# Attention with near key blocks transposed and far key blocks computed already transposed

## The edit

A group of rows is now a half unit h: 4 heads times 4 query blocks, 16 rows, and all 64 halves are written out without a loop. The maximum goes on over all 1024 keys, but its sum is written to SBUF (`tot`), and the exponential by ScalarE that is then transposed reads only the key blocks within two of the query's (3 to 5 of 8). For the other key blocks, once the 16 maxima of a half are known, they are turned, split in three bf16 pieces by GpSimd, sent by way of DRAM into three more rows of the contraction (`qs[120:123]`, against ones), and a second score matmul with keys and queries exchanged gives those blocks transposed with the maximum subtracted; the exponential writes them straight to the operand of the value product (`far_t`). The sums come from the column of ones in `vs`: the product's row 16 of each head is brought over 32 partitions, inverted, sent to DRAM and broadcast back by DMA. The value product covers up to 512 query columns in one matmul. The copies out of PSUM are split as before between ScalarE (`pa`) and VectorE (`pb`), by block lists. The scores' PSUM buffers are now free after the maximum; the buffers of the gated bias are 2 instead of 4. The removed code is that of the listing above; the added code, with loads, stores and semaphore declarations left out, is:

```diff
@@ shape_constants and layer @@
+    ind[24:27] = 1
...
+    neg_d = dram("neg_d", [2, 3, 16, P], BF16)
+    rc_d = dram("rc_d", [2, 4, N // 2], F32)
...
@@ attend @@
+NU = HQ * B
+NR = 16
+NH = 2 * NU
+NX = NH * NR
+NEAR_A = (((0, 1), (0, 1), (0, 1, 2), (1, 2, 3)), ((4, 5, 6), (4, 5, 6), (4, 5), (5, 6)))
+NEAR_B = (((2,), (2, 3), (3, 4), (5, 4)), ((2, 3), (7, 3), (6, 7), (7,)))
+NEAR_AV = (((1, 0, 4), (2, 0, 2), (2, 2, 2), (0, 0, 3), (3, 1, 3), (4, 2, 2), (5, 3, 1)),
+       ((6, 0, 4), (5, 0, 2), (5, 2, 2), (7, 1, 3), (4, 0, 3), (3, 0, 2), (2, 0, 1)))
+FAR = ((((6, 0, 4),), ((7, 0, 4),), ((5, 0, 3), (3, 0, 1)), ((4, 0, 2), (0, 3, 1))),
+       (((1, 0, 4),), ((0, 0, 4),), ((2, 1, 3), (4, 3, 1)), ((3, 2, 2), (7, 0, 1))))
+NF = 4 * len(FAR[0])
+FAR_AV = (((0, 6, 0, 2, 0), (0, 6, 2, 2, 2), (1, 7, 0, 2, 0), (1, 7, 2, 2, 2), (2, 5, 0, 3, 0), (2, 3, 0, 1, 3), (3, 4, 0, 2, 0), (3, 0, 3, 1, 2)),
+      ((0, 1, 0, 2, 0), (0, 1, 2, 2, 2), (1, 0, 0, 2, 0), (1, 0, 2, 2, 2), (2, 2, 1, 3, 0), (2, 4, 3, 1, 3), (3, 3, 2, 2, 0), (3, 7, 0, 1, 2)))
+NEAR_N = len(NEAR_AV[0])
+AV_N = NEAR_N + len(FAR_AV[0])
+FAR_AT, AV_AT, RAW_AT, INV_AT, END_AT = 6, 10, 25, 29, 35
+assert REACH <= 2 * P and NF == NR and AV_N < NR
...
+def place(s, j, c):
+    if s == 0:
+    return 4 * j + c if j < 4 else 14 + c if j == 4 else 3
+    return 4 * (j - 4) + c if j >= 4 else 16 + c if j == 3 else 3
...
+    NG, NFB = 2, 3
...
+    tot = [sb(f"tot{k}", [P, N]) for k in range(2)]
         sc = es.enter_context(nc.psum_tensor("sc", [P, 2, N], F32))
+    pa = es.enter_context(nc.psum_tensor("pa", [P, 4, P], F32))
+    pb = es.enter_context(nc.psum_tensor("pb", [P, 4, P], F32))
+    fb = es.enter_context(nc.psum_tensor("fb", [P, 512], F32))
+    po = es.enter_context(nc.psum_tensor("po", [P, 512], F32))
...
         # sync
+        def place_neg(h):
+            k, s = h // 2 % 2, h % 2
+            sp.wait_ge(neg_split, h + 1)
+            sp.dma_start(neg_d[h % 2].rearrange("c r n -> r c n"), nparts[:]).then_inc(neg_out, 16)
+            sp.wait_ge(neg_out, (h + 1) * 16)
+            sp.dma_start(qs[k][120:123, :, s * 512:(s + 1) * 512], neg_d[h % 2].rearrange("c (h i) n -> c h (i n)", h=4)).then_inc(neg_in, 16)
+        def sums_out(h):
+            sp.wait_ge(raw_done, h + 1)
+            for hh in range(4):
+                sp.dma_start(sums[32 * hh:32 * hh + 32, :], raw[32 * hh + D:32 * hh + D + 1, :].rearrange("p (q r) -> p q r", r=NR)).then_inc(sums_in, 16)
+        def recips_out(h):
+            sp.wait_ge(recip_done, h + 1)
+            sp.dma_start(rc_d[h % 2].rearrange("h (q r) -> (h q) r", r=NR), rsum[:]).then_inc(rc_out, 16)
+        def recips_in(h):
+            sp.wait_ge(rc_out, (h + 1) * 16)
+            if h >= 1:
+                sp.wait_ge(ot_done, h)
+            for hh in range(4):
+                sp.dma_start(rcb[32 * hh:32 * hh + 32, :], rc_d[h % 2, hh:hh + 1, :].to_broadcast([32, 512])).then_inc(rcb_in, 16)
...
         # gpsimd
+        def gated(x):
+            u, h, r = where(x)
+            i, hh = block_of(x)
+            if x % 32 == 0:
+                pool.wait_ge(qk_in[u % 2], (u // 2 + 1) * QK)
+            if x % (B * 32) == 0:
+                pool.wait_ge(slab_in, (u // B + 1) * 16)
+            if x >= NG:
+                pool.wait_ge(max_done, x - NG + 1)
+            pool.tensor_scalar(gbias[x % NG][:, SIDE:SIDE + BAND], slab[:, hh, :], gs[u % 2][:, i, hh:hh + 1], 1.0,
+                               ALU.mult, ALU.mult).then_inc(gbias_done, 1)
+        def split_neg(h):
+            pool.wait_ge(neg_read, h + 1)
+            if h >= 1:
+                pool.wait_ge(neg_out, h * 16)
+            pool.tensor_copy(nparts[:, 0, :], nfull[:]).then_inc(neg_step, 1)
+            pool.wait_ge(neg_step, 3 * h + 1)
+            pool.tensor_tensor(nrest[:], nfull[:], nparts[:, 0, :], ALU.subtract).then_inc(neg_step, 1)
+            pool.wait_ge(neg_step, 3 * h + 2)
+            pool.tensor_copy(nparts[:, 1, :], nrest[:]).then_inc(neg_step, 1)
+            pool.wait_ge(neg_step, 3 * h + 3)
+            pool.tensor_tensor(nparts[:, 2, :], nrest[:], nparts[:, 1, :], ALU.subtract).then_inc(neg_split, 1)
...
         # tensor
+        def scores(x):
+            u, h, r = where(x)
+            i, hh = block_of(x)
+            if x % 32 == 0:
+                pe.wait_ge(qk_in[u % 2], (u // 2 + 1) * QK)
+            if x >= 2:
+                pe.wait_ge(max_done, x - 1)
+            for c in range(2):
+                mm = pe.matmul(sc[:, x % 2, c * 512:(c + 1) * 512], qs[u % 2][0:120, hh, i * P:(i + 1) * P],
+                               ks[u % 2][0:120, hh, c * 512:(c + 1) * 512], start=True, stop=True)
+            mm.then_inc(scores_done, 1)
+        def turn(x):
+            u, h, r = where(x)
+            i, hh = block_of(x)
+            lo = max(i - 2, 0)
+            pe.wait_ge(near_done, x + 1)
+            if x >= 1:
+                pe.wait_ge(copied_a, x)
+            for c, j in enumerate(NEAR_A[h % 2][i % 4]):
+                mm = pe.transpose(pa[:, c, :], probs[x % 2][:, (j - lo) * P:(j - lo + 1) * P], ident[:])
+            mm.then_inc(turned_a, 1)
+            if x >= 1:
+                pe.wait_ge(copied_b, x)
+            if r == 0 and h >= 1:
+                pe.wait_ge(neg_read, h)
+            if r == NR - 1:
+                turn_neg(h)
+            for c, j in enumerate(NEAR_B[h % 2][i % 4]):
+                mm = pe.transpose(pb[:, c, :], probs[x % 2][:, (j - lo) * P:(j - lo + 1) * P], ident[:])
+            mm.then_inc(turned_b, 1)
+        def turn_neg(h):
+            pe.wait_ge(max_done, (h + 1) * NR)
+            pe.transpose(pb[0:NR, 2, :], negm[h % 2][:], ident[:]).then_inc(neg_turned, 1)
+        def far(h, t):
+            s, f, hh, k = h % 2, t // 4, t % 4, h // 2 % 2
+            if t == 0:
+                pe.wait_ge(neg_in, (h + 1) * 16)
+            if h * NF + t >= 1:
+                pe.wait_ge(far_exp, h * NF + t)
+            c = 0
+            for j, q, n in FAR[s][f]:
+                i = 4 * s + q
+                mm = pe.matmul(fb[:, c:c + n * P], ks[k][0:123, hh, j * P:(j + 1) * P], qs[k][0:123, hh, i * P:(i + n) * P],
+                               start=True, stop=True)
+                c += n * P
+            mm.then_inc(far_done, 1)
+        def weigh(h, m):
+            s, k = h % 2, h // 2 % 2
+            if m == 0:
+                pe.wait_ge(copied_a, (h + 1) * NR)
+                pe.wait_ge(copied_b, (h + 1) * NR)
+                pe.wait_ge(v_in[k], (h // 4 + 1) * 16)
+                if h >= 1:
+                    pe.wait_ge(raw_done, h)
+            if m < NEAR_N:
+                j, q, n = NEAR_AV[s][m]
+                c = place(s, j, q)
+            else:
+                f, j, q, n, c = FAR_AV[s][m - NEAR_N]
+                pe.wait_ge(far_exp, h * NF + 4 * f + 4)
+            for hh in range(4):
+                if m < NEAR_N:
+                    of = near_t[h % 2][:, hh, c:c + n, :].rearrange("p c n -> p (c n)")
+                else:
+                    of = far_t[(4 * h + f) % NFB][:, hh, c * P:(c + n) * P]
+                mm = pe.matmul(po[32 * hh:32 * hh + 32, q * P:(q + n) * P], vs[k][:, j, 32 * hh:32 * hh + 32], of,
+                               start=m == 0, stop=m == AV_N - 1, skip_group_check=True)
+            mm.then_inc(weighed, 1)
+        scores(0)
+        scores(1)
+        for x in range(NX + NR + AV_AT + NR):
+            if x + 2 < NX:
+                scores(x + 2)
+            if 1 <= x <= NX:
+                turn(x - 1)
+            h, m = (x - NR - AV_AT) // NR, (x - NR - AV_AT) % NR
+            if 0 <= h < NH and m < AV_N:
+                weigh(h, m)
+            h, t = (x - NR - FAR_AT) // NR, (x - NR - FAR_AT) % NR
+            if 0 <= h < NH:
+                far(h, t)
...
         # vector
+        def bias_and_max(x):
+            u, h, r = where(x)
+            i, hh = block_of(x)
+            c = hh * 4 + i % 4
+            dve.wait_ge(gbias_done, x + 1)
+            dve.wait_ge(scores_done, x + 1)
+            if x == 0:
+                dve.wait_ge(consts_set, 8)
+            if x >= 2:
+                dve.wait_ge(near_done, x - 1)
+            if r == 0 and h >= 2:
+                dve.wait_ge(neg_turned, h - 1)
+            w = window(i)
+            dve.tensor_tensor_reduce(tot[x % 2][:], sc[:, x % 2, :], gbias[x % NG][:, w:w + N], -1.0, 3.0e38,
+                                     ALU.add, ALU.min, negm[h % 2][:, c:c + 1]).then_inc(max_done, 1)
+        def copy_b(x):
+            u, h, r = where(x)
+            i, hh = block_of(x)
+            s, q = h % 2, i % 4
+            dve.wait_ge(turned_b, x + 1)
+            if r == 0 and h >= 2:
+                dve.wait_ge(weighed, (h - 2) * AV_N + NEAR_N)
+            at = [place(s, j, q) for j in NEAR_B[s][q]]
+            step = at[1] - at[0] if len(at) > 1 else 1
```

(203 more changed lines are left out.)

119 lines of the change are left out of this document (11 added, 108 removed).

## The computation

```python
pos_bias = jnp.transpose(rel_embed[buckets], (2, 0, 1))
gates = jax.nn.sigmoid(proj)                       # from the token's own 16 features
gate_out = gate_a * (gate_b * gru_const - 1.0) + 2.0
scores = jnp.einsum('bhid,bhjd->bhij', q, k) * scale + gate_out * pos_bias[None]
attn = jax.nn.softmax(scores, axis=-1)
out = jnp.einsum('bhij,bhjd->bhid', attn, v)
```

## Where the time went without the edit

| what | value |
|---|---|
| median time | 3911.38 us |
| the profiled execution's own time | 3911.91 us |
| its span in the trace | 3910.0 us |
| busy over the span: PE, DVE, ACT, POOL | 91%, 62%, 61%, 31% |
| first and last start of the maximum instruction (L635) | 354.0 us, 2500.4 us |
| two starts of L635 with nothing between them but its own read of the maximum | 1202.26 us, 1203.57 us |
| ACT idle at L688 before its first instruction of a loop body | 93.6 us, 8 times |
| stretch 2600 to 3900 us (behind the attention): PE, DVE, ACT busy | 1154.73, 289.47, 329.73 us of 1300 |
| mean granted TensorE clock over the span | 0.952 |

### Its profile

The page is one execution under the profiler, slowest core; times in us unless marked ns, Lnnn a source line. Parts: engine busy times, 40 slices in busy tenths (PEclk is TensorE's granted clock), DMA queues, the critical chain, the costliest instruction groups (busy, mean ns, idle before and its releaser), DMA issues. The chain is left out here.

```text
span 3910.0 us, 97416 instructions
## 1 busy us (share of the span) xinstructions
PE 3568.9 (91%) x33716; PEld 2765.2 (71%) x33716; DVE 2417.6 (62%) x5455; ACT 2380.6 (61%) x4590; POOL 1222.0 (31%) x1533
## 2 busy tenths in 40 slices
PE   7994999999999999999999999797399999999993
PEld 4553776776767767767767677587288888888882
DVE  5764998997989989979979889667211111111115
ACT  4553998998989989989989889511122222222221
POOL 2432332333323323323323333107422222222221
PEclk9996999999999999999999999898599999999996
DMA  6666242332432242523325332366365566666556
GB/s 199 221 207 121 31 98 42 50 88 39 92 64 39 69 71 31 98 42 45 84 42 98 58 44 69 74 196 199 138 196 190 192 191 195 198 199 197 189 191 205
DMA packets 245374, 468.98 MB, mean 120 GB/s; under 512 B 35714, under 2 KB 141060, under 8 KB 226434
## 3 DMA queue, kind: packets, MB, share of 16 engines
q1 hardware_dynamic: 202626, 393.04, 38.0%
q0 software_dynamic: 26880, 35.87, 4.3%
q10 hardware_dynamic: 15360, 33.56, 2.4%
HBM read 309.87 MB, written 152.58 MB: 118 GB/s over the span
## 5 line engine op out<-in xcount | busy, mean ns | idle before, releaser
L635 DVE CUSTOM_DVE_ANT_0 sc<-sc,gbias 128x1024 f32<-128x1024 f32 x1024 | 1261.8, 1233 | 271.3 <-issue 197.7
L688 ACT ACTIVATE probs<-sc,negm 128x1024 f32<-128x1024 f32 x1024 | 1142.1, 1115 | 189.9 <-DVE negm L635 187.5
L544 POOL TENSOR_SCALAR gbias<-slab_a,gs 128x484 f32<-128x484 f32 x1024 | 683.8, 668 | 1487.4 <-DVE negm L635 1457.5
L577 PEld LDWEIGHTS pt<-ident,probs 128*128 128x128 f32 x8192 | 970.4, 142 | 203.2 <-issue 11.9
L577 PE MATMUL pt<-ident,probs 128*128 128x128 f32 x8192 | 1075.8, 275 | 0.4 <-issue 0.2
L699 ACT ACTIVATE pts<-pt 128x512 f32<-128x512 f32 x1280 | 733.5, 595 | 10.6 <-PE pt L577 10.4
L559 PE MATMUL sc<-ks,qs 128*128 128x512 bf16 x2048 | 630.5, 391 | 110.6 <-DMA gs<-gate_d 46.8
L1193 ACT ACTIVATE f_hid<-f_ph,f_w_up 128x256 f32<-128x256 f32 x576 | 272.7, 473 | 721.9 <-PE f_ph L1154 721.9
L595 PE MATMUL pop<-pts,vs 128*32 128x128 f32 x16384 | 603.3, 277 | 18.0 <-DVE pts L645 6.3
L645 DVE COPY pts<-pt 128x512 f32<-128x512 f32 x768 | 525.7, 684 | 10.6 <-PE pt L577 10.6
L1154 PE MATMUL f_ph<-f_xt,f_w_up 128*128 128x256 f32 x2304 | 512.0, 381 | 5.1 <-DMA f_w_up<-in_w_up 4.5
(11 more groups left out here) (155 smaller groups left out, 2289.8 us busy)
## 6 DMA issues: line engine op xcount, KB each, us to landing
f_w_down<-in_w_down SPq DMA_DIRECT2D x72, 1152.0 KB, 5.3
f_w_up<-in_w_up SPq DMA_DIRECT2D x72, 1028.0 KB, 7.9
xg_d<-fill SPq DMA_DIRECT2D x16, 1820.0 KB, 17.2
ks<-k_d SPq DMA_DIRECT2D x192, 128.0 KB
qs<-q_d SPq DMA_DIRECT2D x192, 128.0 KB
f_xin<-xg_d SPq DMA_DIRECT2D x72, 260.0 KB, 5.4
v_d<-vt SPq DMA_DIRECT2D x16, 1024.0 KB, 6.3
vs<-v_d SPq DMA_DIRECT2D x32, 512.0 KB
```

Source lines behind the costliest of these rows:

```text
L544: pool.tensor_scalar(gbias[r % 4][:, SIDE:SIDE + BAND], slab[:, r % 4, :], gs[k % 2][:, r // 4, r % 4:r % 4 + 1], 1.0, ALU.mult, ALU.mult) ...
L577: mm = pe.transpose(pt[:, bank(k, r, half), j, :], probs[:, r % 2, jj * P:(jj + 1) * P], ident[:])
L635: dve.tensor_tensor_reduce(sc[:, r % 2, :], sc[:, r % 2, :], gbias[r % 4][:, w:w + N], -1.0, 3.0e38, ALU.add, ALU.min, negm[:, r % 4:r % 4 ...
L688: act.activation(probs[:, r % 2, :], sc[:, r % 2, :], ACT.Exp, bias=negm[:, r % 4:r % 4 + 1], scale=-1.0, accum_out=sums[:, i % 2, hh:hh + ...
```

## On the chip

Change in run time: +1.2%.

The changed kernel takes 3959.62 us (median of 6 runs, 3945.68 to 3966.82) against 3911.82 us before (median of 6, 3910.56 to 3912.91). The ratio is 1.0119, 95% interval 1.0099 to 1.014: slower by 1.2%. The profiled execution took 3948.75 us, its span is 3947.0 us.

What follows compares the result with a forecast made beforehand. VectorE was to bound the attention: 1.80 us a row, 1843 us, plus 50 for start and drain and some 20 for GpSimd, about 1915 instead of 2155 us. So 3911 - 240 gives 3671; predicted 3675 us, 3600 to 3780 in 8 of 10.

Steps and rivals of the forecast that it cites:

- the round trips by DRAM have several rows to land in: Attention rows: engines wait only for work an iteration old and DRAM transfers land in time, supporting 1.80 us a row.
- A row's time, 1.80 us: Attention, 1024 rows: expected time of each row after the change, 1843 us in all, against 2.11 us before.
- VectorE as the limit at 1.76 us: Attention row: maximum 1.31 us, copy of 224 columns 0.38, maxima and reciprocals 0.07; VectorE becomes the limit.
- TensorE at 1.63: Attention row on PE: kept score matmuls 0.44 us, transposes 0.52, product 0.45, far scores about 0.22; together 1.63 us.
- the product, set at 0.45 us a row: Value product on PE: the same columns in wider matmuls take 0.45 us a row, an estimate, against 0.53 before.
- The far scores: Second score matmul on PE: 480 added bf16 columns a row, about 0.22 us.
- a copy's whole 0.38 us: VectorE's copy of 224 columns a row, 0.38 us, taken from 684 ns for 512 columns.
- ScalarE's near exponential: Exponential of 544 near columns a row, 0.63 us, by a slope of 1.02 ns a column over 74 ns.
- the 50 us set down for start and drain together: Attention stage: one start and a long drain, far work of the last half then sums by DRAM, add 50 us.
- The 20 us set down for GpSimd's splitting of the maxima: Attention stage: GpSimd's splitting of the maxima delays the next gated bias and adds some 20 us.
- the 94 us of ScalarE idle given to eight restarts of the loop body: Kernel before, attention: each of eight loop bodies restarts the pipeline, which shows as 94 us of ScalarE idle.
- The named way to the slow side: Far scores' single bank loops PE and ScalarE: 2.19 us a row, 4069 us in all; slower overall had chance 0.06.

## Looking back

### Why the prediction was wrong

The forecast was 3675 us, 6% faster; measured were 3959.62 us against 3911.82, 1.2% slower. The main cause is one wait. The rows go in units of 32 (one sequence, four heads) and halves of 16. VectorE takes the reciprocal of a half's softmax sums at a fixed place in its instruction order, 3 rows (4.3 us in the stop that ends at 1214.28 us of the trace) behind the issue of the DMA that brings them. That DMA lands in 2.1 us at the median. But in every second half SyncE has issued 17 loads for the next unit just before it, and then it lands in up to 12.4 us. VectorE stops, and the other engines with it: 255.5 us in 30 stops among the rows, by the trace. With the loads of keys, queries and gates left out from the third unit on, and the waits for them set to match, no such stop was left among the rows and the kernel took 3662.93 us, 297 us less.

- **The step that failed** is "the round trips by DRAM have several rows to land in", which put the engines' waits for these transfers at nothing. It counts rows and sets no landing time against them, and the loads of the next unit do not stand in the forecast at all. The sums' transfer is not even by way of DRAM; what mattered was what else was in flight at that row. The loads had to be looked up in the order of SyncE's program: they stand at rows 22 and 26 of 32, the sums at row 26, the reciprocal at row 29.
- **Where the expected gain went.** The loads start so late because the far scores, which trail by 22 rows, hold the key and query buffers. In the kernel before they were issued at about the start of the unit before the one that uses them, some 70 us ahead (loads issued from 1159.83 us on in its trace, at the start of one unit, for the one that begins at 1230.04), and nobody waited for them or behind them. Here they need 17.9 us and have 8 rows, from the 22nd to the 30th of 32. So there is a second wait behind the first: with the reciprocal alone moved five rows later the stops for the sums were gone, but the kernel still took 3830.2 us, because TensorE and GpSimd then waited for the loads. That is 2.2% less than the kernel before: the sign of the change hung on these five rows.
- **The clock.** That TensorE loses speed behind a stop was not in the sum. The granted clock was 0.67 in the 8.2 us behind a stop and 1.00 ahead of it; row 0 of a unit, which falls into this time, took 2.92 us against 1.86 in the kernel without the loads. This is about 1 us of the 9.5 us lost per unit.
- **A row's time, 1.80 us, was nearly right, its limit was not, so the number is in part luck.** Without the stops 1023 row intervals took 1873.7 us, 1.83 us each. But the forecast had VectorE as the limit at 1.76 us and TensorE at 1.63, and TensorE stayed the limit, 98% busy, with 1829.49/1024 = 1.79 us a row. Its most mis-sized term is the product, set at 0.45 us a row as an estimate for wider matmuls, against the 0.53 before. By the starts in the kernel without the later loads, eight product matmuls over 128, 256 and 384 columns take 0.36, 0.57 and 0.78 us, so 0.15 us a group and 0.21 us for every 128 columns. The 24 narrow ones of before fit the same line (0.15 + 3 x 0.21 = 0.78; measured 0.79). The widths gain nothing here, only the number of groups counts, and that grew from 12 to 15 for 16 rows: (15 x 0.15 + 32 x 0.21)/16 = 0.56 us. The far scores, by the starts of the groups from 500 to 2200 us of that kernel, take 0.26 us a row with their waits instead of 0.22, the transposes 0.56 instead of 0.52. VectorE was busy 1609 us over 1024 rows, 1.57 us each: the maximum and a copy of 256 columns follow each other in 1.48 us, where the forecast added a copy's whole 0.38 us to the 1.31 of a maximum (and 684 ns for 512 columns, from which it says to have the 0.38, give 0.30 for 224 in proportion). ScalarE's near exponential was sized at 0.63 us and takes 0.75 us on average, since its instructions (613 ns for 384 columns, 826 for 640) give 0.83 ns a column over 294 ns, not the 1.02 over 74 taken from instructions that read PSUM; this one reads SBUF.
- **Start, drain and the rest.** The time behind the last maximum grew by 33 us, in line with the 50 us set down for start and drain together. The 20 us set down for GpSimd's splitting of the maxima were not tested by themselves: in the kernel without the later loads VectorE waited 57.1 us in 53 times for the gated bias, and no run shows how much of that the kernel's time holds. Of the 94 us of ScalarE idle given to eight restarts of the loop body, 52.1 are one wait at the start of the stage; the other seven make 41.5. The sum does not use this term.
- **The named way to the slow side** was wrong too. It was that the single PSUM bank of the far scores ties TensorE and ScalarE into one loop, 2.19 us a row. It does not: in the whole trace ScalarE waited 88.0 us for it and TensorE's weight loads 121.8 us for ScalarE, and with the bank unchanged but the loads gone a row took 1.83 us, not 2.19.

So 3675 us was, within 0.4%, the time of this kernel without its later loads, and the error is almost wholly the waits that these loads bring, though the row's time beneath it was put together from a VectorE term too high and a TensorE term too low.

Not shown is why the loads take 17.9 us. By the diff they are 12 transfers of 128 KB, three of 64 and one of 16, 1744 KB, so about 100 GB/s (a KB is 1024 bytes), while the DMA engines are 91% busy from 1194.4 to 1214.3 us; most write 16 partitions each. No run here changed their shape. Nor does a run show a kernel that keeps the loads and has neither wait: how much of the 167 us between 3830.2 and 3662.93 can be had by starting them earlier, as with a third buffer, is open.

### What to carry to other kernels

A DMA result that an engine consumes at a fixed place in its instruction order has to be budgeted with what is in flight at that place: count rows not from the idle landing time, but from the time that the bulk loads issued before it need. When a change makes buffers come free later, look at when their next load can start: here it bunched up with other transfers and had 8 rows to land in where it had a whole unit. And when a wait of 256 us is found, ask what becomes ready during it: removing it here gave back only 129 us, because a second wait stood behind it.

### What the runs showed of the hardware

- Transfers of 2 KB each (32 partitions of 64 bytes), issued behind 17 loads of 2256 KB together (the first of them 7.4 us earlier), landed in up to 12.4 us. From another engine's queue it was up to 11.9 us, with 512 KB moved from ahead of them to behind them 10.7, with only these 512 KB ahead of them 2.9.
- Issuing four small transfers from ScalarE's queue kept ScalarE from its next instruction for 2.5 us.
- TensorE was 97% busy at the full clock ahead of a stop of 8 us; in the 8.2 us behind it the mean granted clock was 0.67, and a row in this time took about 1 us more.
- Product matmuls with a 32-column weight tile and float32 operands, eight records to a group (two for each of four heads), take 0.15 us a group and 0.21 us for every 128 columns, at 128, 256 and 384 columns alike.
